# Experts' second layer as three fp32r products, with weight parts formed by GpSimd during attention

**Profiler page.** One profiled execution on the slowest core, in us unless ns is written; L12 is line 12 of the kernel. 1 busy time (PEld: TensorE's weight loads), 2 busy tenths in 40 slices (PEclk: granted clock), 3 DMA queues, 4 the chain that ended last, 5 costly groups with the idle time before them and its releaser, 6 DMA issues.

```text
span 772.0 us, 15927 instructions
## 1 busy us (share of the span) xinstructions
PE 723.4 (94%) x5014; PEld 597.6 (77%) x5015; DVE 529.8 (69%) x961; ACT 411.1 (53%) x966; POOL 221.3 (29%) x197
## 2 busy tenths in 40 slices
PE   6778999999999999999999999999999999999981
PEld 5666766877687767658999998888888888888870
DVE  2759789688968875866699676656566566565672
ACT  1231556546754672656223147666666666666652
POOL 5773212052205201200300112433423334334253
PEclk9989999999999999999999999999999999999995
DMA  9042422312241245006321018952212122122161
GB/s 296 11 140 53 71 72 83 72 44 66 88 74 38 73 163 86 1 7 219 107 85 36 28 51 300 321 136 41 33 35 41 28 40 40 28 41 33 28 200 46
DMA packets 42347, 64.80 MB, mean 84 GB/s; under 512 B 5056, under 2 KB 31424, under 8 KB 41408
## 3 DMA queue, kind: packets, MB, share of 16 engines
q1 hardware_dynamic: 34880, 53.74, 23.7%
q0 software_dynamic: 7424, 10.49, 8.1%
HBM read 46.12 MB, written 17.96 MB: 83 GB/s over the span
## 4 chain that ended last, share of the span: by engine, by line
PE 77%; DVE 12%; issue 4%; DMA 3%; ACT 2%; POOL 1%; DVEq 0%; POOLq 0%; SPq 0%; ACTq 0%
PE ps L282 33%; PE ps L2079 16%; PE ps L1856 6%; PE ps L2064 4%; PE ps L1830 3%; PE ps L1884 3%; PE ps L1816 2%; DVE mx L1195 2%; PE ps L1878 2%; PE ps L1905 2%; PE ps L1612 1%; PE ps L1799 1%; PE ps L2039 1%; DMA row_sum<-yw,tab_f 1%; DMA late_base<-row_sum,late_idx 1%
## 5 line engine op out<-in xcount | busy, mean ns | idle before, releaser
L2079 PE MATMUL ps<-we,hT 128*128 x624 | 141.2, 379 | 0.1
L2079 PEld LDWEIGHTS ps<-we,hT 128*128 128x128 f32 x624 | 115.5, 190 | 14.7 <-issue 0.5
L1195 DVE TENSOR_REDUCE mx<-ps 128x4 f32<-128x512 f32 (+1 forms) x128 | 103.2, 817 | 19.9 <-PE ps L1856 18.6
L889 ACT ACTIVATE hT<-ps,b1T 128x128 f32<-128x128 f32 x312 | 84.7, 383 | 42.0 <-PE ps L2064 42.0
L622 POOL DMA_INDIRECT row_sum<-yw,tab_f x36 | 57.1, 1587 | 160.9 <-issue 144.6
L1485 DVE COPY hp<-ps 128x512 f32<-128x512 f32 x78 | 53.7, 690 | 57.6 <-PE ps L282 57.6
L784 ACT ACTIVATE pT<-ps 128x256 f32<-128x256 f32 x128 | 49.2, 384 | 69.3 <-PE ps L1878 59.5
L1856 PE MATMUL ps<-k_stack,q_stack 96*128 96x256 f32 (+1 forms) x256 | 69.5, 353 | 3.1 <-DVE res L1063 1.5
L596 POOL DMA_INDIRECT xs<-x_rows,tab_f x39 | 39.9, 1023 | 82.5 <-DVE tab_f L1452 57.0
L953 DVE TENSOR_TENSOR home_even<-we,home_even 128x1024 fp32r<-128x1024 f32 x40 | 47.2, 1221 | 23.5 <-ACT home_even L671 23.5
L787 ACT ACTIVATE pT<-ps 128x256 f32<-128x256 f32 (+1 forms) x128 | 62.4, 487 | 0.0
(11 more groups left out here) (277 smaller groups left out, 1343.7 us busy)
## 6 DMA issues: line engine op xcount, KB each, us to landing
we<-in_w SPq DMA_DIRECT2D x16, 1024.0 KB, 9.7
k_stack<-k_rows SPq DMA_DIRECT2D x24, 256.0 KB, 4.8
k_rows<-k_s SPq DMA_DIRECT2D x16, 256.0 KB, 2.1
q_stack<-q_rows SPq DMA_DIRECT2D x48, 64.0 KB, 5.6
x_raw<-in_xT SPq DMA_DIRECT2D x4, 512.0 KB, 5.1
X_home<-in_x SPq DMA_DIRECT2D x4, 512.0 KB, 8.9
c_raw<-in_cT SPq DMA_DIRECT2D x4, 512.0 KB, 5.1
q_rows<-q_s SPq DMA_DIRECT2D x8, 256.0 KB, 2.7
```

The source lines that it names most:

```text
L889: last = nc.scalar.activation(hT[:, c, :], ps[:, 4 + c // 4, (c % 4) * P:(c % 4 + 1) * P], ACT.Gelu, bias=b1T[:, bass.ds(e * NH + c, 1)])
L1195: nc.vector.tensor_reduce(mx[:, i, 2 * p:2 * p + 2, r0:r0 + nb], ps[:, 2 * ((u + flip) % 2):2 * ((u + flip) % 2) + 2, 0:nb * P].rearrange( ...
L2079: m = nc.tensor.matmul(ps[:, 6, 0:D], hT[:, c, :], w[:, bass.ds(e, 1), KD * HID + c * D:KD * HID + (c + 1) * D].rearrange("p o n -> p (o n)"),
```

**Starting point.**

| | before |
|---|---|
| median of 3 runs | 771.6 us (771.53 to 773.3) |
| the profiled execution's own time | 773.82 us |
| its span | 772.0 us |
| TensorE busy | 723.4 us (94%) |
| VectorE busy | 529.8 us (69%) |
| ScalarE busy | 411.1 us (53%) |
| GpSimd busy | 221.3 us (29%) |
| TensorE busy, 500 to 740 us | 240.00 of 240 us |
| VectorE, ScalarE, GpSimd busy there | 145.69, 159.86, 83.03 us |
| share of the chain that ended last | PE 77%, DVE 12%, issue 4%, DMA 3% |

**Reference program.**

```python
x = layernorm(x + self_attention(x))               # B, S, D = 4, 512, 256, causal
x = layernorm(x + block_sparse_cross_attention(x, ctx))   # 16 heads of 16
# mixture of experts: E, K, HID = 8, 2, 1024
logits = xf @ gate_w + gate_b
top_w, top_i = jax.lax.top_k(logits, K)
gw = jax.nn.softmax(top_w, axis=-1)
combine = (gw[:, :, None] * one_hot(top_i, E)).sum(axis=1)
for e in range(E):
    h = gelu(xf @ w1[e] + b1[e])
    out = out + combine[:, e:e + 1] * (h @ w2[e] + b2[e])
shared = gelu(xf @ ws1 + bs1) @ ws2 + bs2
return layernorm(x + ffn)                          # ffn = out + shared
```

**Change tried.** The expert's second layer becomes three fp32r products. GpSimd forms the high and low parts of all experts' second-layer weights during attention, in 16 halves of 1024 columns, two for each expert; SyncE brings each half in and stores both its parts in DRAM (`w2_parts`). High parts are loaded as the fp32 weights were. The low parts of one tile's expert (1 MB) are fetched for each tile by GpSimd's queue into one of two buffers. The copy of the hidden rows moves from VectorE to ScalarE, the weighting of the result from ScalarE to VectorE, and VectorE splits the Gelu's output. The rings of GpSimd's queue get a scratch of 8192 bytes. Some semaphores are merged, with doubled counts.

```diff
+        w2_parts = nc.dram_tensor("w2_parts", (E, 2, P, NH * D), F, kind="Internal").ap()
+        lo_even = sb("lo_even", [P, NH * D], FR, over)
+        cuts = [sb("cut_first", [P, 2, CUT], FR)]
+        cuts.append(sb("cut_second", [P, 2, CUT], FR, shared))   # over pT_s
...
 @block.sync
+            def raw_piece(b, i, half):
+                n = 2 * b + i
+                if not (isinstance(n, int) and n == 0):
+                    sp.wait_ge(cut_sent[half], 16 * n)
+                sp.dma_start(cuts[half][:, 1, :]..., w2_d[bass.ds(n, 1), ...]).then_inc(raw_in[half], 16)
+            def parts_away(b, i, half):
+                n = 2 * b + i
+                sp.wait_ge(s["cuts_set"], 4 * n + 2 * half + 2)
+                sp.dma_start(w2_parts[bass.ds(n, 1), :, :, half * CUT:(half + 1) * CUT]..., cuts[half]...).then_inc(cut_sent[half], 16)
...
+                if not first:
+                    parts_away(b - 1, 1, 1)
                 else:
+                    sp.wait_ge(s["w1_ps"], 2)
+                raw_piece(b, 0, 1)
...
+                for half in range(2):
+                    parts_away(b, 0, half)
+                raw_piece(b, 1, 0)
                 aug_rows(b, 0)
...
+                    sp.wait_ge(s["w1_ps"], 2 * b + 4)
+                raw_piece(b, 1, 1)
+                parts_away(b, 1, 0)
+                if not last:
                     keys_away(b + 1, 0)
                 aug_rows(b, 1)
+                if last:
+                    parts_away(b, 1, 1)
+                else:
+                    raw_piece(b + 1, 0, 0)
...
-                sp.dma_start(we[:, e, KD * HID:]..., w2_d[e]...).then_inc(s["we_in"], 16)
+                sp.dma_start(we_r[:, e, KD * HID:].bitcast(F), w2_parts[e, 0]).then_inc(s["we_in"], 16)
...
 @block.gpsimd
+            def cut(b, i, half):
+                n = 2 * b + i
+                pool.wait_ge(raw_in[half], 16 * n + 16)
+                nc.gpsimd.tensor_tensor(cuts[half][:, 0, :], cuts[half][:, 1, :].bitcast(F),
+                                        zero[:, :, 0].broadcast_to([P, CUT]), ALU.add).then_inc(s["cuts_set"], 1)
+                pool.wait_ge(s["cuts_set"], 4 * n + 2 * half + 1)
+                nc.gpsimd.tensor_tensor(cuts[half][:, 1, :], cuts[half][:, 1, :].bitcast(F), cuts[half][:, 0, :].bitcast(F),
+                                        ALU.subtract).then_inc(s["cuts_set"], 1)
             def body(b, first, last):
                 if not last:
                     split(a_s, x_raw, ...)
+                cut(b, 0, 0)
+                cut(b, 0, 1)
...
                     split(c_s, c_raw, ...)
+                cut(b, 1, 0)
                 if not first:
                     norm_pow(2 * b, 1)
                     norm_x2(b - 1, 2 * b)
                 if not last:
                     norm_pow(1 if first else 2 * b + 1, 0)
+                cut(b, 1, 1)
...
+            def low_rows(t, q):
+                e = pool.value_load(table[0:1, t:t + 1], min_val=0, max_val=E - 1)
+                if t >= 2:
+                    pool.wait_ge(s["y_ps"], t - 1)
+                pool.dma_start((lo_even, lo_odd)[q][:, :].bitcast(F),
+                               w2_parts[bass.ds(e, 1), 1].rearrange("o p n -> p (o n)")).then_inc(lo_in[q], 16)
...
-            for t in range(4):
-                if t >= 2:
-                    pool.wait_ge(s["xT_ps"], t - 1)
+            pool.wait_ge(s["table_ready"], 1)
+            for half in range(2):
+                pool.wait_ge(cut_sent[half], 16 * E)
+            for t in range(2):
+                rows_in(t, t)
+                low_rows(t, t)
+            for t in range(2, 4):
+                pool.wait_ge(s["xT_ps"], t - 1)
                 rows_in(t, t % 2)
...
             def rows_out(t, q):
                 if t + 4 < TILES:
                     pool.wait_ge(s["xT_ps"], t + 3)
                     rows_in(t + 4, q)
+                if t + 2 < TILES:
+                    low_rows(t + 2, q)
                 if t:
                     pool.wait_ge(yw_sent[1 - q], 8 * (t + q))
                 pool.wait_ge(s["y_out"], t + 1)
...
             for i in range(LATE):
                 late_rows(i)
+            low_rows(BULK + 2, 0)
...
 @block.scalar
+                def h_out(t):
+                    for c in range(2):
+                        act.wait_ge(s["h_ps"], 2 * t + 1 + c)
+                        copy(hp[:, c * 512:(c + 1) * 512], ps[:, 2 + c, :], "h_out")
                 def step(t, q):
+                    h_out(t + 1)
                     x_out(t + 2, q)
                     high(t + 3, 1 - q)
                     gelu(t + 1)
-                    weight(t, q)
...
 @block.vector
-                def h_out(t):
-                    for c in range(2):
-                        nc.vector.tensor_copy(hp[:, c * 512:(c + 1) * 512], ps[:, 2 + c, :]).then_inc(s["h_out"], 1)
+                def h_split(t):
+                    ...
+                    for c in range(2):
+                        h = slice(c * NH // 2, (c + 1) * NH // 2)
+                        dve.wait_ge(s["hT_out"], 2 * t + 1 + c)
+                        nc.vector.tensor_copy(h_hi[:, h, :], hT[:, h, :]).then_inc(s["h_cut"], 1)
+                        dve.wait_ge(s["h_cut"], 4 * t + 2 * c + 1)
+                        lo_of(h_lo[:, h, :], hT[:, h, :], h_hi[:, h, :], "h_cut")
...                                                      # in y_sum
+                    dve.wait_ge(s["y_sum"], t + 1)
+                    nc.vector.tensor_scalar(yw[:, q, :], ysum[:, q, :], meta[:, bass.ds(t, 1), 1], None, ALU.mult)\
+                        .then_inc(s["y_out"], 1)
...
                     for q in range(2):
                         t = 2 * i + q
-                        h_out(t + 1)
                         x_lo(t + 2, q)
                         low(t + 3, 1 - q)
                         y_sum(t, q, True)
+                        h_split(t + 1)
...
 @block.tensor
-                        m = nc.tensor.matmul(ps[:, 6, 0:D], hT[:, c, :], w[:, bass.ds(e, 1), ...], start=c == 0, stop=c == NH - 1)
+                    pe.wait_ge(lo_in[q], 8 * (t - q) + 16)
+                    for half in range(2):
+                        if half:
+                            pe.wait_ge(s["h_cut"], 4 * t + 3)
+                        for c in range(half * NH // 2, (half + 1) * NH // 2):
+                            nc.tensor.matmul(ps[:, 6, 0:D], h_hi[:, c, :], high_rows(c), start=c == 0, stop=False)
+                            nc.tensor.matmul(ps[:, 6, 0:D], h_hi[:, c, :], low[:, c * D:(c + 1) * D], start=False, stop=False)
+                        pe.wait_ge(s["h_cut"], 4 * t + 2 + 2 * half)
+                        for c in range(half * NH // 2, (half + 1) * NH // 2):
+                            m = nc.tensor.matmul(ps[:, 6, 0:D], h_lo[:, c, :], high_rows(c), start=False, stop=c == NH - 1)
...
-    nc = bacc.Bacc("TRN2", target_bir_lowering=False, num_devices=1)
+    nc = bacc.Bacc("TRN2", target_bir_lowering=False, num_devices=1, dynamic_dma_scratch_size=8192)
```

More of the change, by code:

```diff
@@ L70 @@
 PARTS = ((0, 0), (0, 1), (1, 0))
+CUT = NH * D // 2
 PAIRS = HALF // 2
@@ L97, in build @@
         late_ids = nc.dram_tensor("late_ids", (LATE * P,), F, kind="Internal").ap()
+        w2_parts = nc.dram_tensor("w2_parts", (E, 2, P, NH * D), F, kind="Internal").ap()
         over = ExitStack()
+        lo_even = sb("lo_even", [P, NH * D], FR, over)
+        over.close()
+        cuts = [sb("cut_first", [P, 2, CUT], FR)]
         home_odd = sb("home_odd", [P, 2, KD * HID], FR, over)
@@ L106, in build @@
         zero = sb("zero", [P, 1, 1])
+        bcol = sb("bcol", [P, 5, KD])
+        h_lo = sb("h_lo", [P, NH, P], FR, over)
+        over.close()
         causal = sb("causal", [P, P])
         brow = sb("brow", [P, 3, D])
-        bcol = sb("bcol", [P, 5, KD])
         logits = sb("logits", [P, B * NT, E])
@@ L132, in build @@
         v_s = sb("v_s", [P, 2, NT, D], FR, att)
+        cuts.append(sb("cut_second", [P, 2, CUT], FR, shared))
+        shared.close()
         pT_s = sb("pT_s", [P, 2, NT * (NT + 1) // 2, P], FR, att)
@@ L183, in build @@
         ws = sb("ws", [P, EW], F, mo)
+        we_r = sb("we_r", [P, E, EW], FR, over)
+        over.close()
         we = sb("we", [P, E, EW], F, mo)
@@ L197, in build @@
         yw = sb("yw", [P, 2, D], F, mo)
+        lo_odd = sb("lo_odd", [P, NH * D], FR, over)
+        over.close()
         slots = sb("slots", [P, 2, B * NT], F, mo)
@@ L225, in build @@
         xT = sb("xT", [P, 2, 2, KD, P], FR, mo)
+        h_hi = sb("h_hi", [P, NH, P], FR, over)
+        over.close()
         shared_y = sb("shared_y", [P, 2 * KEPT, D], F, mo)
@@ L262, in build @@
           ws_in we_in eb_in r_step r_exp r_exp_in r_ps table_ready slots_ready lanes_set picks_set spots_ps
-          ws_split sxT_ps sx_split sh_ps sh_out sh_split sh_used sy_ps sy_sum sy_out kept_out
-          last_kept w_hi w_lo xT_ps xT_out xT_lo meta_set x_away h_ps h_out hT_ps hT_out y_ps y_sum y_out
```

(83 more changed lines are left out.)

97 lines of the change are left out of this document (49 added, 48 removed).

**Effect.** The edit cost 2.5% of the run time.

The changed kernel took 791.06 us (median of 4, 786.9 to 796.14) where the kernel before took 772.15 us (median of 4): the ratio is 1.0246, with a 95% interval of 1.0173 to 1.0319. It is slower, by about 2.5%; the interval reaches from 1.7 to 3.2%, so whether it is more than 2% is not settled. The predicted 760 us missed, and so did its range. Ratios use the fast executions alone and medians use all, so the two need not divide out.

What follows compares the result with a forecast made beforehand. TensorE was taken as the limit in the expert tiles, where the change saves time. The sum was 771.6 - 24.6 + 5 + 3 + 3 + 2 = 760.0 us, with a range of 745 to 778 us.

Steps and rivals of the forecast that it cites:

- the one on attention: Attention: GpSimd cuts 16 halves, 68 us in all, mostly into idle time; delayed normalisation or SyncE transfers cost 2 us.
- The period of a tile: Expert tiles, TensorE the limit: 7.35 us per tile shrinks by 0.63 us, saving 24.6 us over 39 tiles.
- The 24 products: Expert second layer: 24 fp32r products of 128x256 at 0.124 us each, from the shared layer's products, take 2.99 us.
- The 3.62 us: Expert tiles before the change: the second layer's share of the 7.35 us from one second layer to the next.
- VectorE and ScalarE with their new work: Expert tiles: VectorE an estimated 5.8 us in a period of 6.7 us, ScalarE under 6 us; neither should limit.
- scatter-adds behind fetches: Expert tiles: a scatter-add behind a 1 MB fetch lands late and the next waits; two tiles' slack hides part; 5 us charged.
- 3 at the first tiles: First expert tiles: their rows and low parts come behind each other, a charge of 3 us.
- 3 at the last: Last expert tile: its low part is fetched only after the late gathers, a charge of 3 us.
- The rival that was named: Expert tiles: serial chain of some 8 us per tile, ending near 800 us (milder 7.4 us: 780); chance of slower 0.24.

**Why the prediction was wrong.**

**The main cause.** The kernel became slower because GpSimd's splitting of the weights (32 passes of 1.9 and 2.4 us) disturbs attention, whose last turn (its eighth and last group of transposes) moved from 352.65 to 381.00 us. With these passes cut to 8 columns, and every transfer at full size, it came at 355.89 us and the kernel took 763.07 us, 1.1% less than before by the ratio; with the passes whole and the transfers cut to 64 columns it came at 377.63 us and the kernel took 793.57 us.

**The step that failed** was the one on attention: 68 us of passes run "mostly into idle time" of GpSimd, at a cost of 2 us. The cost in the profiled execution is 28.35 us, some 25 of them from the passes (15 to 30 by other executions of the same attention code). GpSimd was indeed idle there, and it is idle still for most of the stretch. What was not asked is what a busy GpSimd does to VectorE and to the transfers that SyncE issues behind it. Three effects stand behind the 25 us:

- VectorE is held. While a pass streams through SBUF, VectorE's instructions that copy, cast or scale from SBUF to SBUF, or that read two operands from SBUF, end only with the pass: 2.30 and 2.37 us on 32 columns instead of 0.2, the normalisation 0.93 us in the mean instead of 0.40. Up to the last turn VectorE's busy time rose from 261.4 to 281.3 us with the same 519 instructions; with the passes on 8 columns it was 262.4. The Trainium skill ("SBUF — State Buffer", section "Who interferes with whom") states this rule: copy, cast and tensor_scalar can take the port pair that VectorE shares with GpSimd, a tensor_tensor with both inputs in SBUF contends with GpSimd's reads, a tensor_reduce on this chip never does, and the loser blocks for a whole instruction. The trace agrees, down to the tensor_reduce from SBUF that took 0.25 us inside a pass. It does not agree for every GpSimd instruction: beside a power instruction of 1.95 us a CAST took 0.18 us, so here the hold went with the stream, not with the instruction's length. With such power instructions in the place of the passes, GpSimd as busy as ever, the stretch from the first to the fifth turn lost 1.7 us instead of 17.4; with each pass in four instructions it lost 2.7.
- TensorE's clock falls behind the gaps. The waits for VectorE that the trace shows beyond those of before add up to about 16 us (5.0 for `aug`, which is built from the maxima, 5.7 for the normalised rows, 5.0 for the maxima themselves), and 2 us were lost before 45 us, at the start. Of the other 10 us up to 6.6 lie between the third and the fourth turn, where TensorE was busy throughout from 228 to 241 us at a granted clock of 0.50, the 1.2 GHz level: 41.74 us against 35.11 us in the execution without this fall. The same attention code lost 18.0 us there, and 33.2 us in a third execution with more time at half clock. So the loss varies by 15 us with one and the same code, which fits the kernel's own spread of 9 us where before it was 2. That the gaps set the falls off is read from their order in time; gaps of the same kind passed without a long fall in one execution, and no run changed the gaps alone.
- In the first of the four batches something else stands behind the hold. Both kernels that relieved VectorE but kept GpSimd busy had TensorE wait 2.4 and 3.0 us for the queries' rows, and then run at half clock for 28 us or more; up to the first turn they had lost 14.8 and 20.3 us, 12 and 13 of them behind this wait. SyncE issues these rows behind its store of GpSimd's result: with power instructions it stood until 73.06 us for GpSimd, 1.3 us after the next row in its order was ready. With the passes on 8 columns there was neither the wait nor the fall. That the delay of SyncE makes the whole wait, and the wait the fall, is argued; no run moved those transfers alone.

So relieving VectorE alone did not bring the gain back: with the power instructions the kernel took 777.22 us, about as long as before, and only with GpSimd's time gone as well did it take 763.07 us.

**What held.** The period of a tile fell from 7.35 to 6.75 us, 0.60 us for 39 tiles or 23.4 us, against 24.6. The 24 products were forecast at 2.99 us and measured at 2.95, start to start. The 3.62 us from which they were subtracted were of another kind: they run to the end of the last product, and start to start the fp32 layer takes 3.45. The second layer thus saved 0.5 us and not 0.63; the 0.1 us that the rest of the period became shorter, which was not forecast, brought the sum near. That part is luck. VectorE and ScalarE with their new work did not limit: TensorE was busy for all of 560 to 720 us, VectorE for 5.4 us of a period (5.8 were estimated) and ScalarE for 5.6.

**What was given back in the expert tiles.** 5 us for scatter-adds behind fetches, 3 at the first tiles and 3 at the last were forecast, 11 in all. Of the 23.4 us, 13.85 arrived from attention's last turn to the kernel's end, so 9.6 were given back, near the forecast, though not in each place for the reason given:

- Among the expert loads three periods took 26.2 us instead of 20.3, 5.9 us more, with one wait of 3.5 us for a low part, where the scatter-adds landed after 7.7 us. This is the charge of 5 us. With fetches of 64 columns the ten periods took 70.6 us instead of 76.8, so the 1 MB fetches are shown as the cause.
- The first period took 9.53 us, which is 2.2 us more than the one before lost there. TensorE waited 2.06 us in it, and for VectorE's part of the hidden values, not for rows or low parts. With fetches of 64 columns from the third tile on it was no shorter (9.89 us).
- In the last four periods and the final normalisation about 1.6 us were given back, and not to the late fetch of the last low part. With ScalarE's copy of the hidden rows ahead of the normalisation that part took 47.7 us instead of 49.7, although TensorE then waited 6.4 us for the low part; with that fetch at 64 columns too it took 47.6 us.

**The rival that was named**, a serial chain of fetch, gather and scatter-add longer than the old period, did not come: once the expert loads were done the chain kept up with 6.75 us. The loss came from a place to which the prediction gave 2 us and no share of its range. Had the arithmetic of the passes cost nothing, the forecast of 760 us would have been 3 us from the measured 763.07 us.

**What to carry to other kernels.**

Idle time of GpSimd is not free where VectorE is busy with SBUF operands: before work is moved there, look at which VectorE instructions lie beside it, what waits for them, what other queues issue behind GpSimd's result, and what TensorE's clock does behind the gaps; in this attention, with TensorE 96% busy before, waits of some 16 us went with a loss of 28. A kernel with the work shrunk, its transfers and waits kept, shows in one run whether the arithmetic or the traffic costs, and the same code seen in several executions shows how much of the loss comes and goes by itself. A kernel with two edits is set beside the one that has the first of them, and by stretches: a wait that vanishes need not be time that vanishes. When a stall is removed, look for the one that stood behind it: here relieving VectorE brought out a late transfer, and behind TensorE's wait for the last low part stood one for VectorE.

**What the runs showed of the hardware.**

- A GpSimd instruction that streams 1024 columns through SBUF and is under way delays a VectorE CAST, TENSOR_SCALAR or TENSOR_TENSOR of 4 to 32 columns to its own end (2.3 us instead of 0.2), and does not delay a TENSOR_REDUCE from SBUF (0.25 us); four instructions of 256 columns delay less (normalisation mean 0.59 us, against 0.93 with whole passes and 0.40 without); a power instruction of 2 us on 10 columns does not delay at all (0.18 us).
- A power on 10 columns took 1.95 to 2.01 us on GpSimd, on 13 columns 2.42 to 2.45 us, as long as a pass over 1024 columns.
- A fetch of 1 MB on GpSimd's queue cost it 0.57 us to issue, and in the steady stretch one per 6.75 us beside a gather and a scatter-add kept up; while experts' weights loaded it did not (scatter-adds 7.7 us to landing, 3.9 before).
- TensorE ran at a granted clock of 0.50 for 28 us on end while busy without a gap, after a wait of 2.4 us; behind that wait some 12 us were lost up to the next turn.
- 16 fp32 products of 128x256 took 3.45 us from start to the next group's start, 24 fp32r products of the same shape 2.95 us.
